# One sample per Gram matmul in four column tiles, read by the transpose straight out of PSUM, and ten tables instead of nine looked up by matmul

## The chip, the cores and the metric

One Trainium2 chip, one of its cores. The metric is the device time of one execution in microseconds (us); lower is better. Engines: TensorE (PE; its weight loads have rows of their own, PEld), VectorE (DVE), ScalarE (ACT), GpSimd (POOL), and SyncE (SP), which only issues transfers.

## What is computed

A recommendation tower over 2048 samples. Each sample has a dense vector of 128 numbers and one row out of each of 26 tables; the 27 vectors' dot products in pairs (27 x 26 / 2 = 351) are, with the dense vector, the input of a three-layer network.

```python
e = jnp.stack([tbl_0[ids[:, 0]], ..., tbl_25[ids[:, 25]]], axis=1)      # 2048 x 26 x 128
combined = jnp.concatenate([dense_features[:, None, :], e], axis=1)     # 2048 x 27 x 128
interactions = jnp.einsum('bfd,bgd->bfg', combined, combined)           # a 27 x 27 Gram matrix per sample
z = jnp.concatenate([dense_features, interactions[:, iu0, iu1]], axis=1)
h = jnp.concatenate([z, r_dense_features], axis=1)                      # 607 wide
h = jnp.maximum(h @ W_top1 + b_top1, 0.0)                               # 512
h = jnp.maximum(h @ W_top2 + b_top2, 0.0)                               # 256
y = h @ W_top3                                                          # 1
```

Ten of the tables have 1000 rows (2, 3, 6, 8, 9, 15, 22, 23, 24, 25), the others 1250 to 125000.

## The kernel before

**Tiles and units.** The samples are 16 tiles of 128, two tiles (an even and an odd one) to a unit, 8 units. Every engine has its own program, written out by hand in a fixed order; semaphores join them. There is no scheduler.

**Two ways to a table row.** A cold table's rows come by an indirect DMA that POOL issues, one per table and tile (L353), into `emb`; PE transposes them, three or four tables to a `turn(t, r)` (L397, five runs r to a tile), into the PSUM bank `t_ps`, and ACT copies them to `xT` (`copy_cold`, L764). A hot table (1000 rows) stays in SBUF in two parts, `hot_high` and `hot_low`; DVE compares the ids with the row numbers into a 0/1 matrix `onehot` (L607), and `look_up(u, i)` makes 16 matmuls of 128 x 256 for both tiles of unit u at once (L388), which ACT copies to `xT` (`copy_hot`, L755). Nine tables are hot (`HOT`), and in the units named in `LEAN` (3, 5, 7) the first of them is gathered instead. So there are 278 gathers and 69 look-ups. The three `onehot` buffers are used in turn: the matrix for one look-up waits for the end of the one three before it.

**Pace of the gathers.** `keep_pace` holds gather m of a unit until the chunk of the Gram stage or the look-up that it names is done.

**Gram.** `gram(t, c)` (L419) makes a quarter of a tile, a chunk of 32 samples, in 16 matmuls: two samples side by side are the weights (59 columns) and the moving data (54 columns), so that each result holds the two wanted 27 x 27 squares beside two unwanted ones. Two such matmuls, one in PSUM partitions 0 to 58 and one in 64 to 122, make a group of four samples. Each float32 matmul is two rows in the trace. Two buffers `g_ps` take turns by chunk; ACT and DVE copy the squares to `zg` in SBUF (L775, L630), and a chunk waits for the copies of the chunk two before. `pack(t)` then transposes `zg` on DVE in blocks of 32 x 32 (L637) and picks the pairs into `zc` (L642); `turn_z(t)` transposes these on PE (L428), ACT and DVE split them into `z_high` and `z_low` (L784, L650). The bank `t_ps` is shared by `turn` and `turn_z`, so that the next `turn` waits for both.

**Layers.** `layer(u, i)`: i from 0 to 3 is the first layer (L432 to L434, 12 matmuls each), 4 and 5 the second, 6 the last (L479). They run one or two units late, between look-ups and chunks. After the last unit, `last_layers` runs with nothing left to overlap.

**The first unit** also splits the tables, ACT into `g_ps` and DVE into `hot_low` (`bank_part`, `cut_tables`), and the first chunk waits for the last of these.

Of the kernel before, what the change touches and what calls it, by code (L numbers as in the profile page):

```python
# [14 lines left out]
HOT = (2, 3, 6, 8, 9, 22, 23, 24, 25)  # L15
# [4 lines left out]

LEAN = (3, 5, 7)
# [29 lines left out]
def dlrm_tower(nc, dense_t, cold_ids, hot_ids, hot_tables, tables, w_pairs, w_dense, w_dense2, w2, small, y):  # L51
# [7 lines left out]
    FIELDS = COLD + HOT[0:1]  # L59

    def looked(u):

        return range(1 if u in LEAN else 0, NH)

# [38 lines left out]
    PITCH = P  # L103

    WIDE = 2 * FEATS
    TALL = ROWS + FEATS
# [18 lines left out]
    with ExitStack() as ctx:  # L125
# [9 lines left out]
        idx = sb("idx", [P, TILES, NC + 1], I32)  # L135
# [5 lines left out]
        emb = sb("emb", [P, 2, NC + 1, D])  # L141
# [11 lines left out]
        zg = [sb(f"zg{a}", [P, FEATS, ROWS]) for a in range(2)]  # L153
# [26 lines left out]
        g_ps = [ps(f"g_ps{i}", [P, GROUPS, PITCH]) for i in range(2)]  # L180
# [16 lines left out]
        zg_zero = sem("zg_zero")  # L197
# [12 lines left out]
        out_act = sem("out_act")  # L210
        out_dve = sem("out_dve")
# [22 lines left out]
        def gram_out(t, j, c):  # L234

            own = g_ps[c % 2][ROWS * j:ROWS * j + FEATS, :, FEATS * (j % 2):FEATS * (j % 2 + 1)]
            to = zg[t % 2][ROWS * j:ROWS * j + FEATS, :, GROUPS * c:GROUPS * (c + 1)]
            return to, own.rearrange("r n g -> r g n")

        def dve_parts(t, c):  # L240

            return () if t % 2 and c < 2 else (2, 3)

        def dve_chunks(t, c):

            return sum(bool(dve_parts(a, b)) for a in range(t + 1) for b in range(CHUNKS) if (a, b) <= (t, c))

        def hidden_place(u, i):

            if u < UNITS - 1:  # L250
                return h_ps[:, 0:UNIT]
            if i < M1:
                return g_ps[i // 2][:, 4 * (i % 2):4 * (i % 2) + 2, :].rearrange("m a s -> m (a s)")
            return (l_ps[:, 0, :], rows_ps[:, 0:UNIT])[i - M1]
# [64 lines left out]
        def _(pool):  # L319
# [10 lines left out]
            def keep_pace(t, n):  # L330

                u = t // 2
                m = gathers(u) * (t % 2) + n
                if u == 0:
                    if m >= 10:
                        pool.wait_ge(looked_up, min((m - 10) // 3 + 1, NH - 1))
                elif m % 2 == 0:

                    k = m // 2 + 1 - (u in LEAN)
                    if k <= 2 * CHUNKS:  # L340
                        pool.wait_ge(gram_done, 2 * CHUNKS * (u - 1) + k)
                    else:
                        pool.wait_ge(looked_up, lookups(u) + min(k - 2 * CHUNKS, len(looked(u))))

            pool.wait_ge(idx_landed, 16)
            for t in range(TILES):
                for r in range(RUNS):
# [3 lines left out]
                    for n in cold_run(t // 2, r):  # L351
                        keep_pace(t, n)
                        pool.indirect_dma_start(  # L353
                            emb[:, t % 2, n, :], None, tables[FIELDS[n]][:, :],
# [4 lines left out]
        def _(pe):  # L359
# [40 lines left out]
            def gram(t, c):  # L400
                n = CHUNKS * t + c
# [95 lines left out]
            def last_layers():  # L497

                layer(UNITS - 2, M1)
                pe.wait_ge(out_act, CHUNKS * TILES)  # L500
                pe.wait_ge(out_dve, dve_chunks(TILES - 1, CHUNKS - 1))
# [15 lines left out]
            def first_unit():  # L517
# [14 lines left out]
                look_up(0, 8)  # L532
# [18 lines left out]
            for u in range(1, UNITS):  # L551
                even, odd = 2 * u, 2 * u + 1
                if u > 1:
                    look_up(u, 0)
                turn(even, 0)
                if u > 1:
                    look_up(u, 1)
                turn(even, 1)
                if u >= 2:
                    layer(u - 2, M1)  # L560
                look_up(u, 2)
                turn_z(even - 1)
                look_up(u, 3)
                if u >= 2:
                    layer(u - 2, M1 + 1)
                turn(even, 2)
                look_up(u, 4)
# [17 lines left out]
                layer(u - 1, 3)  # L585
                turn(odd, 3)
                gram(even, 2)
                turn(odd, 4)
                gram(even, 3)
                gram(odd, 0)  # L590
                gram(odd, 1)
                gram(odd, 2)
# [5 lines left out]
        def _(dve):  # L598
# [26 lines left out]
            def copy_gram(t, c):  # L625
                if t == 0 and c == 0:
                    dve.wait_ge(zg_zero, 1)
                dve.wait_ge(gram_done, CHUNKS * t + c + 1)
                for j in dve_parts(t, c):
                    last = dve.tensor_copy(*gram_out(t, j, c))  # L630
                last.then_inc(out_dve, 1)

            def pack(t):

                dve.wait_ge(out_act, CHUNKS * (t + 1))
                dve.wait_ge(out_dve, dve_chunks(t, CHUNKS - 1))
                dve.transpose(zf[:].rearrange("p (f g) -> p g f", g=FEATS), zg[t % 2][:]).then_inc(z_turned, 1)  # L637
# [27 lines left out]
            for a in range(2):  # L665
                last = dve.memset(zg[a][:], 0.0)
            last.then_inc(zg_zero, 1)
# [10 lines left out]
            for u in range(UNITS):  # L678
                even, odd = 2 * u, 2 * u + 1
                if u:  # L680
                    pack(even - 1)
                    one_hot(u, 3)
                    if u == 1:
                        cut_weights(0)
                        cut_weights(1)
                    one_hot(u, 4)
                    cut_z(even - 1)
                    one_hot(u, 5)
                    if u == 1:
                        cut_weights(2)  # L690
                        cut_weights(3)
                    one_hot(u, 6)
                    one_hot(u, 7)
                    cut_h(u - 1, 0)
                    for i in range(8, len(looked(u))):
                        one_hot(u, i)
                    cut_h(u - 1, 1)
                    if u + 1 < UNITS:
                        one_hot(u + 1, 0)
                        one_hot(u + 1, 1)  # L700
                    cut_h(u - 1, 2)
                copy_gram(even, 0)
                if u == 0:
                    one_hot(1, 1)
                elif u + 1 < UNITS:
                    one_hot(u + 1, 2)
                copy_gram(even, 1)
# [3 lines left out]
                if u:  # L711
                    cut_h(u - 1, 3)
# [263 lines left out]
```

## Time and profile before

| | |
|---|---|
| time, median of 3 runs | 382.73 us (382.37 to 382.77) |
| the profiled execution's own time | 382.38 us |
| its span in the profile | 380.6 us |
| granted clock of TensorE, mean | 0.969 |
| instructions | 9822 |
| busy: DVE, ACT | 268.8 us (71%), 191.1 us (50%) |
| copies out of `g_ps`: ACT x160, DVE x96 | 52.7 us, 36.9 us |
| memory traffic | 35.64 MB, 94 GB/s |

The span runs from the first instruction to the last; the time of an execution holds some 1.8 us more. Busy time of PE is modelled at its ends, since matmuls overlap. A granted clock of 1 is 2.4 GHz.

### The profile page before, as it was taken

To read this page: it belongs to the slowest core of one execution; us is meant where nothing else is said; L and a number is where in the kernel's file an instruction comes from. 1 tells how busy PE (TensorE), PEld (TensorE's weight loads), DVE (VectorE), ACT (ScalarE), POOL (GpSimd) and SP (SyncE) were. 2 spreads that over 40 slices of the span, in tenths; PEclk is the share of its full clock that TensorE was granted. 3 is DMA by queue.
4 is the path that set the end of the run, shared out by engine and by line. 5 is a ranking of instruction groups with operands and counts; after the bars stand their busy time and mean duration, and the time that the engine had idled before them with its cause. 6 is when DMAs were issued, how large, how long until landed. Compare 5 with 4: busy or idle time off the path is not lost.

```text
span 380.6 us, 9822 instructions
## 1 busy us (share of the span) xinstructions
PE 335.9 (88%) x4118; PEld 317.1 (83%) x4118; DVE 268.8 (71%) x275; ACT 191.1 (50%) x424; POOL 267.2 (70%) x287
## 2 busy tenths in 40 slices
PE   1997886897999999985999989996999989997896
PEld 1886785796899889984999979995899979996786
DVE  6698969979894889555796688737596698902551
ACT  1479545456633674363532674354623476254543
POOL 7777777777777777777777777777777777777000
PEclk9999899999999999999899999997699999999799
DMA  6964831333233423323224332423333241321000
GB/s 226 340 216 98 257 93 55 90 93 93 70 91 87 93 82 83 92 64 97 59 84 91 85 95 69 106 56 83 82 73 105 68 108 54 82 58 50 16 2 1
DMA packets 23012, 35.64 MB, mean 94 GB/s; under 512 B 6252, under 2 KB 16748, under 8 KB 22968
## 3 DMA queue, kind: packets, MB, share of 16 engines
q0 software_dynamic: 8896, 18.24, 18.2%
q1 hardware_dynamic: 13976, 16.77, 15.3%
q8 instruction: 33, 0.54, 0.5%
q14 instruction: 11, 0.09, 0.1%
q10 hardware_dynamic: 96, 0.00, 0.0%
HBM read 34.98 MB, written 0.01 MB: 92 GB/s over the span
## 4 chain that ended last, share of the span: by engine, by line
PE 43%; POOL 21%; issue 11%; DVE 11%; ACT 7%; DMA 4%; POOLq 0%; SPq 0%; DVEq 0%; ACTq 0%
POOL emb L353 21%; PE l_ps L388 21%; PE g_ps L419 8%; DVE onehot L607 6%; DMA emb<-in_tbl,idx 3%; PE t_ps L397 3%; ACT zg L775 3%; PE l_ps L380 3%; DVE zg L630 2%; PE h_ps L432 2%; PE h_ps L434 2%; PE h_ps L433 2%; ACT hot_high L734 1%; ACT g_ps L741 1%; PE t_ps L428 1%
## 5 line engine op out<-in xcount | busy, mean ns | idle before, releaser
L353 POOL DMA_INDIRECT emb<-in_tbl,idx x278 | 265.0, 953 | 85.0 <-issue 79.6
L607 DVE TENSOR_TENSOR onehot<-hot_idx,rows_ps 128x2048 fp32r<-128x2048 int32 x69 | 155.8, 2281 | 6.8 <-PE l_ps L380 3.1
L419 PEld LDWEIGHTS g_ps<-xT 128*59 128x59 f32 x2048 | 66.2, 145 | 17.7 <-issue 10.0
L388 PE MATMUL l_ps<-onehot,hot_low 128*128 128x256 f32 x528 | 77.8, 290 | 3.5 <-DVE onehot L607 1.6
L419 PE MATMUL g_ps<-xT 128*59 128x54 f32 x2048 | 73.0, 231 | 8.9 <-ACT zg L775 4.0
L388 PE MATMUL l_ps<-onehot,hot_high 128*128 128x256 f32 x528 | 74.7, 285 | 0.0
L388 PEld LDWEIGHTS l_ps<-onehot,hot_low 128*128 128x128 f32 x528 | 68.3, 192 | 5.3 <-ACT xT L755 2.4
L388 PEld LDWEIGHTS l_ps<-onehot,hot_high 128*128 128x128 f32 x528 | 68.8, 194 | 0.0
L764 ACT COPY xT<-t_ps 128x384 f32<-128x384 f32 (+1 forms) x80 | 47.3, 592 | 34.0 <-PE t_ps L397 33.4
L775 ACT COPY zg<-g_ps 27x216 f32<-27x216 f32 x160 | 52.7, 329 | 20.9 <-PE g_ps L419 17.1
L397 PE MATMUL t_ps<-ident,emb 128*128 128x128 f32 x278 | 46.4, 285 | 18.6 <-DMA emb<-in_tbl,idx 14.3
L755 ACT COPY xT<-l_ps 128x512 f32<-128x512 f32 (+1 forms) x37 | 25.8, 698 | 71.8 <-PE l_ps L388 69.9
L660 DVE TENSOR_TENSOR h_low<-h,h_high 128x256 fp32r<-128x256 f32 x32 | 13.6, 425 | 56.4 <-ACT h L807 56.3
L630 DVE COPY zg<-g_ps 27x216 f32<-27x216 f32 x96 | 36.9, 384 | 20.7 <-PE g_ps L419 18.4
L397 PEld LDWEIGHTS t_ps<-ident,emb 128*128 128x128 f32 x278 | 32.0, 145 | 21.9 <-issue 16.9
L432 PE MATMUL h_ps<-z_high,wz_low 128*128 128x256 f32 (+1 forms) x112 | 33.9, 303 | 1.5 <-ACT h L807 1.5
L637 DVE STREAM_TRANSPOSE zf<-zg 128x864 f32<-128x864 f32 x16 | 30.8, 1924 | 1.5
L433 PE MATMUL h_ps<-z_low,wz_high 128*128 128x256 f32 (+1 forms) x112 | 31.6, 282 | 0.0
L434 PE MATMUL h_ps<-z_high,wz_high 128*128 128x256 f32 (+1 forms) x112 | 31.5, 282 | 0.0
L432 PEld LDWEIGHTS h_ps<-z_high,wz_low 128*128 128x128 f32 (+1 forms) x112 | 21.3, 190 | 3.2 <-ACT h L807 2.2
L806 ACT ACTIVATE h_high<-h_ps,small_s 128x256 fp32r<-128x256 f32 x28 | 13.3, 476 | 19.9 <-PE h_ps L434 19.5
L433 PEld LDWEIGHTS h_ps<-z_low,wz_high 128*128 128x128 f32 (+1 forms) x112 | 21.4, 191 | 0.0
(64 smaller groups left out, 291.4 us busy)
## 6 DMA issues: line engine op xcount, KB each, us to landing
hot_idx<-in_hot_ids SPq DMA_DIRECT2D x69, 128.0 KB
stage<-in_hot_tables SPq DMA_DIRECT2D x9, 512.0 KB, 6.3
emb<-in_tbl,idx POOLq DMA_INDIRECT x278, 2.6
dT<-in_dense_t SPq DMA_DIRECT2D x8, 128.0 KB
wz<-in_W_pairs SPq DMA_DIRECT2D x1, 512.0 KB
w2s<-in_W_top SPq DMA_DIRECT2D x1, 512.0 KB
wz<-in_W_dense SPq DMA_DIRECT2D x1, 256.0 KB
wd<-in_W_dense SPq DMA_DIRECT2D x1, 256.0 KB
```

The costliest lines, as they stand in the source:

```text
L353: pool.indirect_dma_start(emb[:, t % 2, n, :], None, tables[FIELDS[n]][:, :], bass.IndirectOffsetOnAxis(ap=idx[:, t, n:n + 1], axis=0)).th ...
L388: last = pe.matmul(out, part[:, h, P * k:P * (k + 1)], picks[:, k, :], start=(part is hot_low and k == 0), stop=(part is hot_high and k == ...
L397: last = pe.transpose(bank[:, i, :], emb[:, t % 2, n, :], ident[:])
L419: last = pe.matmul(g_ps[c % 2][2 * ROWS * two:2 * ROWS * two + TALL, i, 0:WIDE], pair.rearrange("d s f -> d (s f)")[:, 0:TALL], pair[:, :, ...
L432: pe.matmul(out, w_low, x_high, start=start, stop=False)
L433: pe.matmul(out, w_high, x_low, start=False, stop=False)
L434: return pe.matmul(out, w_high, x_high, start=False, stop=stop)
L607: dve.tensor_tensor(onehot[n % ONEHOTS][:], here, rows, ALU.is_equal).then_inc(onehot_ready, 1)
L630: last = dve.tensor_copy(*gram_out(t, j, c))
L637: dve.transpose(zf[:].rearrange("p (f g) -> p g f", g=FEATS), zg[t % 2][:]).then_inc(z_turned, 1)
L764: act.copy(xT[:, t % 2, :, 1 + places[0]:2 + places[-1]], t_ps[:, 0:len(places), :].rearrange("d f s -> d s f")).then_inc(emptied, 1)
L775: last = act.copy(*gram_out(t, j, c))
```

## The change

`HOT` becomes ten tables (15 is added) in all units, and `LEAN` goes: 256 gathers and 80 look-ups, ten to a unit. `gram` takes one sample per matmul: its 32 columns of `xT` (27 and 5 of padding) are the weights, 27 columns the moving data, and four samples go to PSUM partitions 0, 32, 64 and 96. A chunk is now 32 matmuls. `g_ps` takes turns by tile, holds a whole tile's squares and nothing unwanted, and `pack` transposes straight out of it; both copies, `zg` and their semaphores go. A tile's first chunk waits for the transpose of the tile two before. The first two look-ups of a unit stand in the Gram stage of the unit before, the gathers' waits are renumbered, and `h2` shares its memory with `h1`.

```diff
-HOT = (2, 3, 6, 8, 9, 22, 23, 24, 25)
+HOT = (2, 3, 6, 8, 9, 15, 22, 23, 24, 25)
-LEAN = (3, 5, 7)
...
-        return range(1 if u in LEAN else 0, NH)
+        return range(NH)
...
-        h2 = sb("h2", [P, M2, UNIT])
+        h2 = h1
...
-        g_ps = [ps(f"g_ps{i}", [P, GROUPS, PITCH]) for i in range(2)]
+        g_ps = [ps(f"g_ps{i}", [P, P // GROUP, ROWS]) for i in range(2)]
...
-                    k = m // 2 + 1 - (u in LEAN)
-                    if k <= 2 * CHUNKS:
-                        pool.wait_ge(gram_done, 2 * CHUNKS * (u - 1) + k)
-                    else:
+                    k = m // 2
+                    if 0 < k <= 2 * CHUNKS:
+                        pool.wait_ge(gram_done, 2 * CHUNKS * (u - 1) + (min(k, CHUNKS) if u == 1 else k))
+                    elif k:
...
             def gram(t, c):
-                n = CHUNKS * t + c
...
+                    if t >= 2:
+                        pe.wait_ge(z_turned, t - 1)
-                if n >= 2:
-                    pe.wait_ge(out_act, n - 1)
-                    pe.wait_ge(out_dve, dve_chunks(*divmod(n - 2, CHUNKS)))
-                for i in range(GROUPS):
-                    s0 = GROUP * (GROUPS * c + i)
-                    for two in range(2):
-                        pair = xT[:, t % 2, s0 + 2 * two:s0 + 2 * two + 2, :]
-                        last = pe.matmul(g_ps[c % 2][2 * ROWS * two:2 * ROWS * two + TALL, i, 0:WIDE],
-                                         pair.rearrange("d s f -> d (s f)")[:, 0:TALL],
-                                         pair[:, :, 0:FEATS], start=True, stop=True)
+                for i in range(GROUPS * c, GROUPS * (c + 1)):
+                    for j in range(GROUP):
+                        sample = xT[:, t % 2, GROUP * i + j, :]
+                        last = pe.matmul(g_ps[t % 2][ROWS * j:ROWS * (j + 1), i, 0:FEATS], sample, sample[:, 0:FEATS],
+                                         start=True, stop=True)
...
             def last_layers():
...
+                    if i % 2 == 0:
+                        pe.wait_ge(z_turned, TILES - 1 + i // 2)
                     hidden_chunk(UNITS - 1, i, PQ, True, False)
                 turn_z(TILES - 1)
                 layer(UNITS - 2, M1 + 1)
+                layer(UNITS - 2, M1 + M2)
                 pe.wait_ge(z_cut, TILES)
                 last_first_part(0)
                 last_first_part(1)
-                layer(UNITS - 2, M1 + M2)
...
-            def copy_gram(t, c):
-                if t == 0 and c == 0:
-                    dve.wait_ge(zg_zero, 1)
-                dve.wait_ge(gram_done, CHUNKS * t + c + 1)
-                for j in dve_parts(t, c):
-                    last = dve.tensor_copy(*gram_out(t, j, c))
-                last.then_inc(out_dve, 1)
...
-                dve.wait_ge(out_act, CHUNKS * (t + 1))
-                dve.wait_ge(out_dve, dve_chunks(t, CHUNKS - 1))
-                dve.transpose(zf[:].rearrange("p (f g) -> p g f", g=FEATS), zg[t % 2][:]).then_inc(z_turned, 1)
+                dve.wait_ge(gram_done, CHUNKS * (t + 1))
+                dve.transpose(zf[:].rearrange("p (f g) -> p g f", g=FEATS),
+                              g_ps[t % 2][:, :, 0:FEATS].rearrange("p n g -> p g n")).then_inc(z_turned, 1)
```

In the first unit ACT splits tables 0 to 3 first instead of in the middle, and its last `bank_part` now stands behind `copy_hot(0, 4)`, which waits for the tenth look-up.

On PE, the end of a unit's Gram stage read before as follows, from the last two runs of transposes of `emb` to the next unit's first look-up (x16 is a chunk):

```order
L397 MATMUL t_ps<-ident,emb 128x128 x3
L419 MATMUL g_ps<-xT 59x54 x16
L397 MATMUL t_ps<-ident,emb 128x128 x3
L419 MATMUL g_ps<-xT 59x54 x64
L428 MATMUL t_ps<-ident,zc 128x128 x3
L419 MATMUL g_ps<-xT 59x54 x16
L388 MATMUL l_ps<-onehot,hot_low 128x256 x8
L388 MATMUL l_ps<-onehot,hot_high 128x256 x8
```

Now the same stretch of PE is (x32 is a chunk):

```order
L373 MATMUL t_ps<-ident,emb 128x128 x3
L392 MATMUL g_ps<-xT 32x27 x32
L364 MATMUL l_ps<-onehot,hot_low 128x256 x8
L364 MATMUL l_ps<-onehot,hot_high 128x256 x8
L392 MATMUL g_ps<-xT 32x27 x32
L364 MATMUL l_ps<-onehot,hot_low 128x256 x8
L364 MATMUL l_ps<-onehot,hot_high 128x256 x8
L392 MATMUL g_ps<-xT 32x27 x32
L400 MATMUL t_ps<-ident,zc 128x128 x3
L392 MATMUL g_ps<-xT 32x27 x32
```

All four chunks of the even tile stand before the last `turn`, and between the odd tile's chunks stand the next unit's first two look-ups.

On DVE, the same place read before, from the last `onehot` of the Gram stage on:

```order
L607 TENSOR_TENSOR onehot<-hot_idx,rows_ps 128x2048
L630 COPY zg<-g_ps 27x27x8 x2
L660 TENSOR_TENSOR h_low<-h,h_high 128x256
L655 TENSOR_TENSOR z_low<-dT,z_high 128x256
L630 COPY zg<-g_ps 27x27x8 x4
L637 STREAM_TRANSPOSE zf<-zg 128x27x32
L642 COPY zc<-zf 128x364
L630 COPY zg<-g_ps 27x27x8 x2
L650 TENSOR_TENSOR z_low<-t_ps,z_high 128x3x128
```

Now it reads:

```order
L581 TENSOR_TENSOR onehot<-hot_idx,rows_ps 128x2048
L626 TENSOR_TENSOR h_low<-h,h_high 128x256
L621 TENSOR_TENSOR z_low<-dT,z_high 128x256
L602 STREAM_TRANSPOSE zf<-g_ps 128x27x32
L608 COPY zc<-zf 128x364
L581 TENSOR_TENSOR onehot<-hot_idx,rows_ps 128x2048
L616 TENSOR_TENSOR z_low<-t_ps,z_high 128x3x128
```

The copies are gone, the transpose has `g_ps` as its source, and a one-hot matrix stands between it and the cut of `z`.

## Rows read from the trace of the kernel before

**Rows 1.** The page: busy us (share) xinstructions, and the chain's shares by engine.
```profile
PE 335.9 (88%) x4118; PEld 317.1 (83%) x4118; DVE 268.8 (71%) x275; ACT 191.1 (50%) x424; POOL 267.2 (70%) x287
...
PE 43%; POOL 21%; issue 11%; DVE 11%; ACT 7%; DMA 4%; POOLq 0%; SPq 0%; DVEq 0%; ACTq 0%
```

**Rows 2.** Timeline of POOL, first two gathers and last: start us, us, engine line.
```profile
3.34 1.14 POOL L353 DMA_INDIRECT emb<-in_tbl,idx  x1 [0.53 <-DMA idx<-in_cold_ids]
4.78 0.94 POOL L353 DMA_INDIRECT emb<-in_tbl,idx  x1 [0.30 <-issue]
...
351.89 0.94 POOL L353 DMA_INDIRECT emb<-in_tbl,idx  x1 [0.30 <-issue]
```

**Rows 3.** Timeline of PE: unit 6's first and last look-up; unit 7's first; a chunk.
```profile
275.07 1.22 PE L388 MATMUL l_ps<-onehot,hot_low 128*128 128x256 f32 x8
...
299.40 1.12 PE L388 MATMUL l_ps<-onehot,hot_low 128*128 128x256 f32 x8
...
301.32 0.60 PE L397 MATMUL t_ps<-ident,emb 128*128 128x128 f32 x4
...
316.43 1.21 PE L388 MATMUL l_ps<-onehot,hot_low 128*128 128x256 f32 x8
...
343.57 1.08 PE L419 MATMUL g_ps<-xT 128*59 128x54 f32 x32
344.58 0.66 PE L397 MATMUL t_ps<-ident,emb 128*128 128x128 f32 x4
```

**Rows 4.** Windows (length, then busy us and instructions): first to eighth chunk and on; unit 6.
```profile
41.29:92.80 51.51, 43.70 (x633) 40.51 (x633) 43.71 (x48) 27.63 (x67) 39.31 (x41) 1.00 0.37 102
275.07:316.43 41.36, 40.09 (x524) 38.54 (x520) 32.35 (x32) 21.16 (x51) 31.30 (x34) 1.00 0.35 86
```

**Rows 5.** Timeline of PE, two chunks cut ever later, 3 to 6 rows in.
```profile
274.06 0.31 PE L419 MATMUL g_ps<-xT 128*59 128x54 f32 x3
...
274.06 0.32 PE L419 MATMUL g_ps<-xT 128*59 128x54 f32 x4
...
274.06 0.36 PE L419 MATMUL g_ps<-xT 128*59 128x54 f32 x5
...
46.94 0.32 PE L419 MATMUL g_ps<-xT 128*59 128x54 f32 x4 [0.91 <-DVE zg L630]
...
46.94 0.34 PE L419 MATMUL g_ps<-xT 128*59 128x54 f32 x5 [0.91 <-DVE zg L630]
...
46.94 0.37 PE L419 MATMUL g_ps<-xT 128*59 128x54 f32 x6 [0.91 <-DVE zg L630]
```

**Rows 6.** Timeline of PE: one chunk, and two without a wait between them.
```profile
91.81 1.08 PE L419 MATMUL g_ps<-xT 128*59 128x54 f32 x32
94.43 1.94 PE L419 MATMUL g_ps<-xT 128*59 128x54 f32 x64 [1.55 <-DVE zg L630]
```

**Rows 7.** Timeline, other float32 matmuls: of 256 moving columns; weights alone, one moving column.
```profile
18.81 1.03 PE L380 MATMUL l_ps<-onehot,stage 128*128 128x256 f32 x4
...
18.81 1.46 PE L380 MATMUL l_ps<-onehot,stage 128*128 128x256 f32 x6
...
290.89 0.30 PEld L479 LDWEIGHTS h_ps<-small_s,h 128*128 128x128 f32 x2
...
290.89 0.97 PEld L479 LDWEIGHTS h_ps<-small_s,h 128*128 128x128 f32 x8
```

**Rows 8.** The page's groups: shapes, count, busy us, mean ns of one, idle before.
```profile
L607 DVE TENSOR_TENSOR onehot<-hot_idx,rows_ps 128x2048 fp32r<-128x2048 int32 x69 | 155.8, 2281 | 6.8 <-PE l_ps L380 3.1
...
L637 DVE STREAM_TRANSPOSE zf<-zg 128x864 f32<-128x864 f32 x16 | 30.8, 1924 | 1.5
```

**Rows 9.** Timeline, the way of one `turn_z` through PE, ACT and DVE.
```profile
283.10 0.49 PE L428 MATMUL t_ps<-ident,zc 128*128 128x128 f32 x3
...
283.62 0.48 ACT L784 CAST z_high<-t_ps 128x384 fp32r<-128x384 f32 x1 [1.76 <-PE t_ps L428]
...
284.14 0.56 DVE L650 TENSOR_TENSOR z_low<-t_ps,z_high 128x384 fp32r<-128x384 f32 x1 [0.54 <-ACT z_high L784]
```

**Rows 10.** Timeline of PE at the end: last `turn` of `emb`, last `turn_z`.
```profile
354.63 0.87 PE L397 MATMUL t_ps<-ident,emb 128*128 128x128 f32 x3 [1.33 <-DMA emb<-in_tbl,idx]
...
366.41 0.52 PE L428 MATMUL t_ps<-ident,zc 128*128 128x128 f32 x3 [0.81 <-DVE zc L642]
```

More of the change, by code:

```diff
@@ L232, in weight_chunk @@
             return w2_high[:, i - K1, :], w2_low[:, i - K1, :], w2s[:, i - K1, :]
[L234 to L246, printed above, removed]
         def hidden_place(u, i):
@@ L531, in first_unit @@
                 turn(0, 4)
-                look_up(0, 8)
+                for i in range(8, NH):
+                    look_up(0, i)
                 gram(0, 0)
@@ L561, in _ @@
                 look_up(u, 2)
+                turn(even, 1)
+                look_up(u, 3)
                 turn_z(even - 1)
-                look_up(u, 3)
                 if u >= 2:
                     layer(u - 2, M1 + 1)
+                look_up(u, 4)
                 turn(even, 2)
-                look_up(u, 4)
                 look_up(u, 5)
@@ L677, in _ @@
             one_hot(1, 0)
-            for u in range(UNITS):
-                even, odd = 2 * u, 2 * u + 1
[L680 to L707, printed above, removed]
+            one_hot(1, 1)
+            dve.wait_ge(w1_landed, 64)
+            dve.tensor_tensor(wz[:, PQ, :], wz[:, PQ, :], wd2[:], ALU.add).then_inc(wd_summed, 1)
+            cut_dense(0)
+            one_hot(1, 2)
+            pack(0)
+            one_hot(1, 3)
+            cut_z(0)
+            for u in range(1, UNITS):
+                even, odd = 2 * u, 2 * u + 1
+                pack(even - 1)
+                one_hot(u, 4)
+                one_hot(u, 5)
+                cut_z(even - 1)
+                if u == 1:
+                    for i in range(K1):
+                        cut_weights(i)
+                one_hot(u, 6)
+                one_hot(u, 7)
+                one_hot(u, 8)
+                cut_h(u - 1, 0)
+                for i in range(9, len(looked(u))):
+                    one_hot(u, i)
+                cut_h(u - 1, 1)
                 if u == 1:
@@ L765, in copy_cold @@
                          t_ps[:, 0:len(places), :].rearrange("d f s -> d s f")).then_inc(emptied, 1)
-            def copy_gram(t, c):
-                if c == 0 and t >= 2:
-                    act.wait_ge(z_turned, t - 1)
-                if c == 0 and t == 0:
-                    act.wait_ge(zg_zero, 1)
-                act.wait_ge(gram_done, CHUNKS * t + c + 1)
-                for j in range(GROUP - len(dve_parts(t, c))):
-                    last = act.copy(*gram_out(t, j, c))
-                last.then_inc(out_act, 1)
             def copy_z(t):
@@ L817, in first_unit @@
             def first_unit():
-                table_part(3)
+                for h in range(4):
+                    table_part(h)
                 bank_part(0)
@@ L832, in first_unit @@
                 bank_part(4)
+                place_dense(0)
                 copy_hot(0, 2)
@@ L921, in _ @@
             layer(UNITS - 2, M1 + 1)
-            layer(UNITS - 1, 0)
-            layer(UNITS - 1, 1)
             layer(UNITS - 2, M1 + M2)
-            for i in range(2, LAYERS):
+            for i in range(LAYERS):
                 layer(UNITS - 1, i)
@@ L945 @@
     laid["dense_t"] = dense.reshape(P // 4, 4, B // (2 * P), 2, D).transpose(2, 4, 3, 1, 0).reshape(-1, D, 2 * P)
[L947 to L950 removed]
+    laid["cold_ids"] = laid.pop("ids")[:, list(COLD)]
+    laid["hot_ids"] = ids.reshape(P, B // P, -1)[:, :, list(HOT)].transpose(1, 2, 0).reshape(
+        B // (2 * P), 2, len(HOT), P).transpose(0, 2, 1, 3).reshape(-1, 2 * P)
     rows = pair_rows()
@@ L957 @@
         _np.pad(laid[f"tbl_{f}"], ((0, P * HOT_ROWS - laid[f"tbl_{f}"].shape[0]), (0, 0))) for f in HOT])
-    for f in HOT[1:]:
+    for f in HOT:
         del laid[f"tbl_{f}"]
```

119 lines of the change are left out of this document (43 added, 76 removed).

## The prediction

> **What bounds the kernel now.** I read the page first. PE is busiest, but the chain passes through POOL and an unexplained "issue" for a third of the span [rows 1]. So the next view is POOL's timeline. The reader is to see a metronome: the second gather starts at 4.78, the 278th at 351.89 [rows 2], 276 steps in 347.1 us, 1.26 us each. Nearly all steps are 0.95 of work and 0.30 of pause whatever the other engines do; I take 1.25 for a step without a wait. After the last gather nothing but the end is left, 28.7 us. POOL's queue of 278 gathers is the bound. PE is close behind: from the first look-up of unit 6 to that of unit 7 it takes 41.36 us and idles 1.27 [rows 3, 4], against 34 x 1.25 = 42.5 for POOL. A change that takes gathers away gains only as far as PE gets faster too. So the price of a Gram chunk decides.
>
> **Fewer gathers.** 256 instead of 278 end 22 x 1.25 = 27.5 us earlier. One more look-up per unit (two more in units 3, 5 and 7) costs PE 301.32 - 299.40 = 1.92 us [rows 3]; two transposes go, 0.11 each (the difference between four and three of them, 0.60 and 0.49 [rows 3, 9]). DVE pays 2.28 for each one-hot matrix [rows 8], which it has time for once its copies are gone.
>
> **The Gram matmuls.** Now a chunk runs 32 rows of the trace in 1.94 - 1.08 = 0.86 us [rows 6]: 27 ns a row, 108 ns for a group of four samples, and with its start and end 1.01 us, 344.58 - 343.57 [rows 3]. What does one row need? Another float32 matmul streams 256 columns per row in (1.46 - 1.03)/2 = 0.215 us, 0.84 ns a column; loading 128 weight columns takes (0.97 - 0.30)/6 = 0.112 us, 0.87 ns a column [rows 7]. The 54 columns of a Gram row then need 45 ns, its 59 weight columns 51 ns. One in 27 ns is possible only if two rows run at a time, one in each of the two column tiles. The cut timelines bear that out: in one chunk the fourth row starts 0.01 after the third and the fifth 0.04 to 0.05 after that; in another the steps are 0.02 and 0.03 [rows 5]. The sum is always 54 ns and the offset is free, which is how two independent streams look. In its own tile a row thus takes 54 ns: 51 of weights and 3 more, or 45 of columns and 9 more.
>
> With one sample per matmul a row has 32 weight columns (28 ns) and 27 moving ones (23 ns), so 31 or 32 ns in its tile. No row of this trace shows four tiles. The bounds: if four streams run side by side, two rows of 31.5 per tile, 63 ns per group; if only two, 126; if a row can't come oftener than every 27 ns at all, 8 x 27 = 216. I take 63, since the streams seen are independent of each other and nothing in them points to a limit of two; 126 and 216 are rivals. A chunk is then 8 x 0.063 + 0.15 = 0.65 us.
>
> **The copies.** ACT's 160 and DVE's 96 copies go, and with them the waits of a chunk for them. The transpose reads PSUM instead of SBUF. It takes 1.92 now [rows 8]; DVE's cut of `z` reads 384 elements from PSUM in 0.56 [rows 9], no slower per element than the transpose runs, so I leave 1.92. At worst it doubles; that lies beside look-ups except once at the end, 1.9 us. Below nothing it can't go, as the elements are the same. What is late next on ACT and DVE is named under the unit.
>
> **The unit.** PE's 40.09 busy us of unit 6 [rows 4], + 1.92, - 0.22. The Gram stage there had six chunks of 1.01 and a joined pair of 1.74, 7.80; eight of 0.65 are 5.20: - 2.60. Two waits are new. The odd tile's first chunk follows the last `turn` directly and waits for ACT's copy: PE's start to ACT's end is 284.10 - 283.10 = 1.0 [rows 9], less the turn's own 0.35 gives 0.65. And the next unit's first `turn` waits for the cut of `z`, 284.70 - 283.10 = 1.6 after `turn_z` [rows 9], of which `turn_z` and one chunk cover 1.0: another 0.65 with what DVE adds. Queued behind these two on PE are chunks and look-ups, so they count. Sum: 40.09 + 1.92 - 0.22 - 2.60 + 1.30 = 40.5 us, just over POOL's 32 x 1.25 = 40.0. PE and POOL are balanced, PE a hair slower. The pace waits do not hold POOL back there: gather 2 of a unit waits for a chunk that ends 3 us before it is due.
>
> **The beginning.** The first chunk starts at 41.29 [rows 4]; it waits for the tables' split, which DVE and ACT set. One more one-hot matrix is 2.28 [rows 8], and 0.3 is my estimate for the rest, so 43.9. From there to the end of unit 1's fourth chunk it was 51.5, with 7.8 idle [rows 4]. Twelve chunks save 12 x 0.36 = 4.3, a look-up adds 1.9, transposes save 0.2, and of the idle time 5.4 goes (estimate: waits for copies, for gathers and for a one-hot matrix now made earlier): 92.8 + 2.6 - 4.3 + 1.9 - 0.2 - 5.4 = 87.4.
>
> **The end.** Six units of 40.5 bring the same point of unit 7 to 330.4. Then: `turn` and wait 1.1; three joined chunks 1.65; the even tile's `z` cut 1.6 later, at 4.35; the transpose, queued behind that cut on DVE, 1.92, at 6.3; six matmuls that now wait for the transpose and stand ahead of the last `turn_z`, 0.7, at 7.0. From the last `turn_z` to the end it was 380.6 - 366.41 = 14.2 [rows 10]; the last layer of the unit before is moved ahead of work that covered its wait for ACT, + 0.75. That is 22.0, span 352.4. The profiled execution took 382.38 with a span of 380.6, so 1.8 is added: **354.2 us**, 28.2 less than that execution; the median, 382.73, lies 0.35 above it, which I neglect.
>
> **The rivals.**
> - *POOL stays the bound.* 4.78 + 254 x 1.25 = 322.3 for the last gather, + 2.74 to its transposes [rows 2, 10] + 0.4 + 21.6: span 347, time 349. It is the floor of the forecast; it needs PE under 39.7 per unit.
> - *The tiles share a path.* Columns per group stay 108 moving and grow from 118 to 128 for weights. If the two streams already fill a common port, a group stays at 108 ns and a chunk at 1.01: 64 x 0.36 = 23 us more, less some 2 of waits then covered: 375. For it: 108 columns in 108 ns would be a round rate; against it: a lone stream moves a column in 0.84 ns [rows 7] and two of them one in 0.50, so whatever they share was not full with one, and no row shows it full with two.
> - *Only two rows at a time* (the other side). Program order gives both rows of one matmul and then the next tile's. If a row can't pass one that waits for its tile, only neighbours overlap, and a group of four matmuls takes 4 x 31.5 = 126 ns, however many tiles there are. A chunk is 1.16, the unit 40.5 + 8 x 0.51 - 0.4 = 44.2; 93.5 + 6 x 44.2 + 24.0 = 382.7, time 384.5, slower by 0.5%. From about 121 ns per group on it decides for slower. Against it: the free offset in [rows 5] does not suit a strict queue. The Trainium skill, "TensorE: Matmul & The Clock Gate" (Part 3), says that matmuls start and end strictly in program order; by that rule the time would be this rival's.
> - *Each row has its floor.* A row comes every 27 ns now; if that is the least, twice as many rows make a chunk 64 x 0.027 + 0.15 = 1.88, 64 x 1.23 = 79 more, 430. For it: 27 ns is all that the trace shows. Against it: single steps of 0.01 [rows 5]. The Trainium skill, "TensorEngine Tiling (Array Packing)" (Instruction Overhead), gives each matmul some 60 cycles of overhead up to 60 columns and warns against tiling a dimension that is already small; at 25 ns a row it would make 422.
>
> **How the numbers follow.** Four streams, with POOL or PE at the bound: 0.50, its own range 348 to 362. Shared path 0.15, two at a time 0.20 (378 to 390), a floor per row 0.12, others 0.03. I forecast 354. The range that leaves out the floor and little more is 348 to 388. Faster by over 0.2% (what a measurement of this kernel can tell from no change): all of the first, nearly all of the second, a fifth of the third, 0.70; within 0.2%: 0.05; slower 0.25.
>
> **What would show it.** POOL: 256 gathers at 1.25, the last start near 325 to 331. A lone chunk of 64 rows: starts 0.5 us apart from first to last if four stream, 1.0 if two, 1.7 with a floor. Copies out of `g_ps` gone, the transpose still 1.9. A unit of PE near 40.5. I am wrong if the rows in different tiles do not overlap, or if DVE's one-hot matrices, now 80, make PE wait in every unit.

## Result: 381.2 us, and the profile of the changed kernel

The changed kernel takes 381.24 us (median of 26 runs, 379.01 to 387.11), the kernel before 382.32 beside it (26 runs, 381.94 to 382.92). The ratio is 0.9969, 95% interval 0.9954 to 0.9984: faster by 0.3%, where 7.4% were forecast. Two of the 26 runs, 385.31 and 387.11, were in a slower state and are left out of the ratio. The profiled execution has a span of 380.2 us.

The page of the changed kernel, engines, queues, chain and groups, stands against [rows 1, 8]:

```profile
PE 340.3 (90%) x6320; PEld 319.5 (84%) x6320; DVE 254.6 (67%) x189; ACT 146.1 (38%) x269; POOL 246.4 (65%) x265
...
q8 instruction: 50, 0.82, 0.9%
...
PE 86%; issue 4%; ACT 4%; DMA 3%; DVE 3%; SPq 0%; DVEq 0%
...
L329 POOL DMA_INDIRECT emb<-in_tbl,idx x256 | 244.3, 954 | 94.8 <-issue 67.5
L581 DVE TENSOR_TENSOR onehot<-hot_idx,rows_ps 128x2048 fp32r<-128x2048 int32 x80 | 180.0, 2280 | 26.1 <-PE l_ps L364 19.9
L392 PEld LDWEIGHTS g_ps<-xT 128*32 128x32 f32 x4096 | 47.0, 113 | 31.1 <-issue 26.1
L602 DVE STREAM_TRANSPOSE zf<-g_ps 128x864 f32<-128x864 f32 x16 | 30.6, 1910 | 6.9 <-PE g_ps L392 6.8
```

POOL has left the chain, and PE holds 86% of it. The transpose out of PSUM costs what it did. The idle time ahead of the Gram's weight loads has grown: 26.1 us of it end in "issue", where PE waits for nothing that a semaphore shows. In the kernel before it was 10.0 of 17.7:

```profile
L419 PEld LDWEIGHTS g_ps<-xT 128*59 128x59 f32 x2048 | 66.2, 145 | 17.7 <-issue 10.0
...
q8 instruction: 33, 0.54, 0.5%
```

The line q8 is instructions. The changed kernel has 50 packets of 16 KB for 12,640 matmuls and weight loads of PE, the kernel before 33 for 8,236. That is 17 packets more for 4,404 instructions more, about 256 instructions to a packet and 64 bytes to an instruction.

PE's timeline in the chunk stage of unit 2 (start us, us, engine line; idle before in brackets), against [rows 3, 6]:

```profile
131.67 0.76 PE L392 MATMUL g_ps<-xT 128*32 128x27 f32 x64
132.36 0.55 PE L373 MATMUL t_ps<-ident,emb 128*128 128x128 f32 x3
132.83 0.98 PE L392 MATMUL g_ps<-xT 128*32 128x27 f32 x64
133.75 0.55 PE L373 MATMUL t_ps<-ident,emb 128*128 128x128 f32 x3
...
137.07 0.66 PE L392 MATMUL g_ps<-xT 128*32 128x27 f32 x52
138.32 0.31 PE L392 MATMUL g_ps<-xT 128*32 128x27 f32 x12 [0.60 <-issue]
138.56 0.55 PE L373 MATMUL t_ps<-ident,emb 128*128 128x128 f32 x3
139.99 0.95 PE L392 MATMUL g_ps<-xT 128*32 128x27 f32 x64 [0.88 <-ACT xT L719]
140.87 1.21 PE L364 MATMUL l_ps<-onehot,hot_low 128*128 128x256 f32 x8
...
142.96 0.45 PE L392 MATMUL g_ps<-xT 128*32 128x27 f32 x31
143.73 0.46 PE L392 MATMUL g_ps<-xT 128*32 128x27 f32 x33 [0.32 <-issue]
```

A chunk that runs undisturbed takes 132.36 - 131.67 = 0.69 us, where 0.65 were forecast. The next takes 133.75 - 132.83 = 0.92, since one step in it is 0.2 us long. The chunk at 137.07 breaks off after 52 of its 64 rows and goes on 0.60 us after PE has run dry. Of steps of over 0.15 us between the starts of two rows of one chunk (called pauses here) the trace has 27, 11.9 us together.

Nine of the 27 are longer than 0.5 us, 7.8 us together, and these follow the packets on q8: each ends 2.3 to 2.6 us after the start of one. In this trace and in those of the nine runs below that have all 64 rows in a chunk there are 86 pauses of over 0.5 us, and all 86 end 2.2 to 3.0 us after a packet's start, while the packets themselves come at uneven times. They also stand at the same places in PE's program. Counted in matmuls from the start, the first six long pauses of the changed kernel end at number 723, 1,098, 1,224, 1,981, 2,107 and 4,374; the run with the new Gram in the old order has long pauses at 723, 1,098, 1,225, 1,980, 2,108 and 4,376 among its own. The other 18 steps, of 0.16 to 0.39 us and 4.1 us together, do not follow the packets; their cause stays open.

PE's windows (length, then busy us and instructions; granted clock third from the end) from the first chunk to the end of unit 1's fourth, over the six units from there, and to the end, against [rows 4]:

```profile
47.07:94.62 47.55, 44.33 (x1027) 40.76 (x1027) 40.71 (x34) 19.91 (x40) 34.83 (x37) 0.94 0.38 97
94.62:352.95 258.33, 245.66 (x4741) 232.62 (x4740) 172.11 (x123) 92.14 (x180) 177.21 (x186) 0.99 0.32 81
352.95:380.20 27.25, 20.03 (x377) 18.78 (x377) 7.31 (x10) 7.01 (x17) 0.00 (x0) 0.87 0.02 3
```

A unit takes 258.33 / 6 = 43.06 us and not 40.5. The start is late too. ACT's and PE's timelines there:

```profile
25.53 1.01 ACT L696 CAST g_ps<-stage 128x1024 fp32r<-128x1024 f32 x1
31.56 0.64 ACT L735 COPY xT<-dT 128x256 f32<-128x256 f32 x1 [5.02 <-DMA dT<-in_dense_t]
32.00 0.63 ACT L710 COPY xT<-l_ps 128x512 f32<-128x512 f32 x1
```

```profile
32.68 2.08 PE L364 MATMUL l_ps<-onehot,hot_low 128*128 128x256 f32 x8 [3.84 <-ACT xT L710]
...
47.10 1.07 PE L392 MATMUL g_ps<-xT 128*32 128x27 f32 x64 [2.94 <-DVE hot_low L591]
```

The change also puts `place_dense(0)` ahead of the third pair's `copy_hot` in ACT's order of the first unit. ACT waits 5.02 us for the dense features, and the fifth look-up waits 3.84 us for the copy behind them.

### The profile page after: what moved, and what is told of

Same layout as the page of the kernel before. It is cut to its first block, busy times and chain, and to the rows that moved or that the text cites. A ratio compares the mean times of both kernels' runs of the same rounds, so it can differ in the third digit from the quotient of the medians.

```text
span 380.2 us, 13907 instructions
## 1 busy us (share of the span) xinstructions
PE 340.3 (90%) x6320; PEld 319.5 (84%) x6320; DVE 254.6 (67%) x189; ACT 146.1 (38%) x269; POOL 246.4 (65%) x265
## 4 chain that ended last, share of the span: by engine, by line
PE 86%; issue 4%; ACT 4%; DMA 3%; DVE 3%; SPq 0%; DVEq 0%
PE l_ps L364 39%; PE g_ps L392 14%; PE t_ps L373 9%; PE h_ps L404 6%; PE h_ps L405 5%; PE h_ps L406 5%; PE l_ps L356 2%; DMA dT<-in_dense_t 2%; DVE onehot L581 2%; PE h_ps L451 2%; PE t_ps L400 2%; ACT xT L719 1%; DMA hot_idx<-in_hot_ids 1%; ACT xT L710 1%; DVE hot_low L591 1%
## 5 line engine op out<-in xcount | busy, mean ns | idle before, releaser
L329 POOL DMA_INDIRECT emb<-in_tbl,idx x256 | 244.3, 954 | 94.8 <-issue 67.5
L581 DVE TENSOR_TENSOR onehot<-hot_idx,rows_ps 128x2048 fp32r<-128x2048 int32 x80 | 180.0, 2280 | 26.1 <-PE l_ps L364 19.9
L364 PE MATMUL l_ps<-onehot,hot_low 128*128 128x256 f32 x616 | 91.3, 291 | 7.5 <-ACT xT L710 6.9
L364 PEld LDWEIGHTS l_ps<-onehot,hot_low 128*128 128x128 f32 x616 | 80.3, 194 | 9.4 <-ACT xT L710 8.1
L364 PE MATMUL l_ps<-onehot,hot_high 128*128 128x256 f32 x616 | 87.7, 286 | 0.0
L392 PEld LDWEIGHTS g_ps<-xT 128*32 128x32 f32 x4096 | 47.0, 113 | 31.1 <-issue 26.1
L392 PE MATMUL g_ps<-xT 128*32 128x27 f32 x4096 | 56.1, 198 | 18.1 <-issue 7.7
L710 ACT COPY xT<-l_ps 128x512 f32<-128x512 f32 x40 | 31.6, 790 | 67.2 <-PE l_ps L364 62.4
L602 DVE STREAM_TRANSPOSE zf<-g_ps 128x864 f32<-128x864 f32 x16 | 30.6, 1910 | 6.9 <-PE g_ps L392 6.8
L406 PE MATMUL h_ps<-z_high,wz_high 128*128 128x256 f32 (+1 forms) x112 | 31.5, 282 | 0.0
L406 PEld LDWEIGHTS h_ps<-z_high,wz_high 128*128 128x128 f32 (+1 forms) x112 | 21.2, 189 | 0.0
```

What stands on the lines that cost most here:

```text
L329: pool.indirect_dma_start(emb[:, t % 2, n, :], None, tables[COLD[n]][:, :], bass.IndirectOffsetOnAxis(ap=idx[:, t, n:n + 1], axis=0)).then ...
L364: last = pe.matmul(out, part[:, h, P * k:P * (k + 1)], picks[:, k, :], start=(part is hot_low and k == 0), stop=(part is hot_high and k == ...
L392: last = pe.matmul(g_ps[t % 2][ROWS * j:ROWS * (j + 1), i, 0:FEATS], sample, sample[:, 0:FEATS], start=True, stop=True)
L406: return pe.matmul(out, w_high, x_high, start=False, stop=stop)
L581: dve.tensor_tensor(onehot[n % ONEHOTS][:], here, rows, ALU.is_equal).then_inc(onehot_ready, 1)
L710: act.copy(xT[:, :, :, place:place + count], l_ps[:, 0:count, :].rearrange("d h (a s) -> d a s h", a=2)).then_inc(hot_out, 1)
```

## The experiments

Two theories stood at first for the missing 27 us: PE's instruction supply with ACT's order at the start, or something in the new Gram itself (rows that share a rate, a port, POOL still in the way).

**The dense placing moved back.**

```diff
                 table_part(7)
                 bank_part(4)
-                place_dense(0)
                 copy_hot(0, 2)
                 copy_cold(0, 2)
                 table_part(8)
                 bank_part(5)
+                place_dense(0)
```

> One line of the changed kernel moved: in ACT's queue of the first unit the placing of the dense features stands behind the eighth table's parts again, where the kernel before has it, and not ahead of the copy of the third pair of look-ups. Theory (ACT's queue blocks the start): in the changed kernel ACT waits 5.0 us there for the dense features and PE's fifth look-up waits 3.84 us for the copy behind it; with the line moved the wait is gone, the first Gram chunk starts at 43.3 to 44.2 us in place of 47.1, and the time falls by 2.5 to 3.8 us, to about 378. Rival (the tables' split or the one-hot matrices set the start): the first chunk moves by less than 1 us and the time by less than 0.8 us.

Measured: 381.28 us median (376.45 to 382.03, 6 runs), ratio to the kernel before 0.9936 (0.9896 to 0.9976), profiled span 376.8. The first chunk starts at 44.10, 3.0 earlier, as the theory has it. The gain in time is between nothing and 3 us and not settled by these runs. PE's timeline in the profiled execution shows where the early start is lost again:

```profile
44.10 1.08 PE L392 MATMUL g_ps<-xT 128*32 128x27 f32 x64 [2.94 <-DVE hot_low L591]
45.11 1.12 PE L373 MATMUL t_ps<-ident,emb 128*128 128x128 f32 x4
46.16 1.08 PE L392 MATMUL g_ps<-xT 128*32 128x27 f32 x64
47.16 0.55 PE L373 MATMUL t_ps<-ident,emb 128*128 128x128 f32 x3
47.64 0.45 PE L392 MATMUL g_ps<-xT 128*32 128x27 f32 x31
50.54 0.65 PE L392 MATMUL g_ps<-xT 128*32 128x27 f32 x33 [2.45 <-issue]
```

In the changed kernel these first chunks ran at a clock of 0.5 (1.2 GHz), 1.1 us each, and none of them paused; here the third one comes at full clock and stands still for 2.45 us. By the end of unit 1's fourth chunk this execution is at 95.5 us, later than the changed kernel's 94.62.

**Half of the Gram matmuls.**

```diff
-                    for j in range(GROUP):
+                    for j in range(GROUP // 2):
```

> The changed kernel with the Gram matmuls of only two of each four samples, in column tiles 0 and 1 (the other half of the Gram matrices is left out); each tile that is used has as many rows as before, but PE has 4096 instructions fewer. Theory A (PE's instruction supply: pauses inside chunks come where PE runs through its instructions faster than they are fetched): the pauses inside chunks, 8 us in all now, are gone, a chunk still takes 0.50 us from first to last start since each tile has its 16 rows, and the time falls by 9 to 13 us, to 368 to 372. Rival B (the pauses come from something else, such as the port that gathers and copies write through): they stay, and only the 0.06 us of each of 64 chunks go, 4 us: 377. Rival C (rows of all tiles share one rate of 8 to 9 ns): a chunk falls to 0.28 us, first to last start, and with B's pauses the time is near 361.

Measured: 360.87 us (360.61 to 361.08, 4 runs), ratio 0.943 (0.9415 to 0.9444), span 359.2. Not one step of over 0.15 us is left inside a chunk; those expected to go, put at 8 us, are 11.9 by the count above. A chunk's starts span 0.504 us in every one at full clock: 16 rows of 31.5 ns in each of two tiles, so C is out. A's mechanism holds, with a gain above the 368 to 372 that it gave. The chunk, the weight loads, q8 and the windows that answer to the three above:

```profile
136.28 0.69 PE L392 MATMUL g_ps<-xT 128*32 128x27 f32 x32
...
L392 PEld LDWEIGHTS g_ps<-xT 128*32 128x32 f32 x2048 | 38.2, 114 | 19.8 <-issue 16.3
```

```profile
q8 instruction: 34, 0.56, 0.6%
```

```profile
47.87:91.23 43.36, 41.02 (x643) 38.48 (x643) 40.51 (x34) 20.03 (x40) 32.30 (x34) 0.96 0.38 94
91.23:336.67 245.44, 236.12 (x3204) 225.09 (x3205) 172.05 (x124) 91.89 (x180) 178.51 (x189) 1.00 0.34 85
336.67:359.15 22.48, 17.69 (x249) 16.60 (x249) 7.22 (x10) 7.03 (x17) 0.00 (x0) 1.00 0.01 2
```

Only 64 x 0.06 = 3.8 us of the 20.4 saved are shorter chunks. The 16 packets fewer go with exactly 4,096 instructions fewer, 256 to a packet. Of the idle time ahead of the weight loads 16.3 us still end in "issue", with no pause left: that total alone does not tell a pause.

**The new Gram alone**, in the order of the kernel before: its `gram` and `pack` as changed, all copies of `g_ps` and the tile `zg` dropped, nine tables, 278 gathers.

> The kernel before (nine tables, its own order of passes, 278 gathers) with the new Gram alone: one sample per matmul in four column tiles, turned out of PSUM, all copies of it gone. Theory (POOL's gathers bound the kernel before): POOL runs the same 278 gathers 1.25 to 1.26 us apart, the last starts near 350, and only the end gets shorter by its four chunks: 377 to 381 us, at most 5 us faster. Rival (PE with its copies' waits bounds the kernel before): the time falls by a third of a microsecond for each of 64 chunks and by its waits, to 360 or below.

Measured: 391.21 us (388.56 to 391.66, 4 runs), ratio 1.0208 (1.0181 to 1.0236), slower than either theory, neither of which had counted the pauses. The old order has four chunks in a row (the even tile's last, the odd tile's first three). PE's timeline of them in units 1 and 2:

```profile
94.15 1.72 PE L394 MATMUL g_ps<-xT 128*32 128x27 f32 x111
97.00 1.87 PE L394 MATMUL g_ps<-xT 128*32 128x27 f32 x128 [1.12 <-issue]
101.55 0.34 PE L394 MATMUL g_ps<-xT 128*32 128x27 f32 x17 [2.68 <-issue]
...
138.53 1.36 PE L394 MATMUL g_ps<-xT 128*32 128x27 f32 x90
141.70 1.81 PE L394 MATMUL g_ps<-xT 128*32 128x27 f32 x128 [1.81 <-issue]
146.52 0.75 PE L394 MATMUL g_ps<-xT 128*32 128x27 f32 x38 [3.01 <-issue]
```

Between two pauses stand exactly 128 rows, 256 instructions, one packet's worth, and two such blocks begin 101.55 - 97.00 = 4.6 and 146.52 - 141.70 = 4.8 us apart. PE runs one in 1.9. Over the whole kernel 39 steps of over 0.15 us inside chunks take 42 us. The clock follows. This is the last pause of unit 1, and what came after it (granted clock third from the end):

```profile
99.00:101.60 2.60, 0.05 (x4) 0.05 (x8) 0.00 (x0) 0.00 (x0) 1.99 (x3) 1.00 0.27 73
102.50:105.80 3.30, 3.30 (x76) 3.24 (x64) 2.85 (x3) 0.38 (x1) 2.58 (x3) 0.50 0.25 65
```

```profile
PEclk9999888999899987999699995999679996999989
```

**Nine tables, the changed order.**

```diff
-HOT = (2, 3, 6, 8, 9, 15, 22, 23, 24, 25)
+HOT = (2, 3, 6, 8, 9, 22, 23, 24, 25)
```

> The changed kernel with nine tables in all units, field 15 gathered again: 272 gathers for 256, and one look-up less per unit. Theory (in the changed kernel PE bounds, at 43.1 us per unit as measured, 1.93 of it the tenth look-up; POOL needs 34 x 1.25 = 42.5 per unit here): PE falls to 41.1 and POOL becomes the bound again at 42.5, the start is 2 to 5 us earlier as one table less is split; the last gather starts near 345 to 347 and the time is 369 to 374. Rival (a table's look-up is cheaper for the kernel than its 16 gathers, the reason for the change): the time is above that of the changed kernel, 383 to 390.

Measured: 373.74 us (372.49 to 375.32, 5 runs), ratio 0.9774 (0.9749 to 0.9798): the theory holds, and this is a version that beats both kernels by 2%. POOL's last gather starts at 342.69, where 4.78 + 270 x 1.25 gives 342.3, so POOL bounds it again.

**Other work between the chunks.** The orders of PE, ACT and DVE are changed; the core of it on PE:

```diff
                 turn(odd, 0)
-                layer(u - 1, 2)
                 gram(even, 0)
                 turn(odd, 1)
+                layer(u - 1, 1)
                 gram(even, 1)
                 turn(odd, 2)
-                layer(u - 1, 3)
+                layer(u - 1, 2)
                 gram(even, 2)
                 turn(odd, 3)
+                layer(u - 1, 3)
                 gram(even, 3)
                 turn(odd, 4)
-                gram(odd, 0)
                 if u + 1 < UNITS:
                     look_up(u + 1, 0)
+                gram(odd, 0)
...
```

> The changed kernel with the dense placing moved back (as in the run before) and PE's, ACT's and DVE's orders changed so that other work stands between chunks: each of the passes of three hidden layers between two chunks of the even tile, each early look-up ahead of a chunk of the odd tile, turn_z between its second and third and the second layer's first pass between its third and fourth. Nothing is added or left out. Theory (instructions are fetched 256 at a time and no faster than 3.4 to 4.0 us apart, so that PE starves where a stretch holds more of them): the chunk stage now has 18.6 us of PE's work for some 1240 instructions, which need 17 to 19 us, so the pauses of over 0.15 us inside chunks fall from 15 us (with the dense placing moved) to under 6 us, the clock falls less often, and the time is 366 to 373 us. Rival (a chunk's 128 instructions in 0.7 us are too dense whatever stands around it): pauses of 10 us or more stay, and the time stays within 377 to 382.

> The same with nine tables in all units (272 gathers). POOL's gathers should bound it: 4.78 + 270 x 1.25 = 342.3 for the last one and about 26 us behind it, 366 to 370 us; with fewer pauses than the nine-table form of the changed kernel (14.9 us of them, 373.7 us). Rival (PE still sets the time through its pauses): 372 to 375.

Measured: 381.12 us (379.51 to 383.76, 12 runs), ratio 0.9963 (0.9941 to 0.9985), 12.3 us of pauses, and with nine tables 374.12 (372.82 to 375.31), ratio 0.9772. Both theories missed the time, and both rivals' numbers hold: pauses of 10 us or more stay, and the times lie in 377 to 382 and in 372 to 375. Behind the first 90 us the pauses of over 0.25 us fell from 11 in the changed kernel (10 with the dense placing moved back) to 5. The waits only changed place: the 0.88 us ahead of the odd tile's first chunk and the half microsecond ahead of the next unit's first `turn` are gone, but PE now waits 0.80 us ahead of the ninth look-up, whose cover, the hidden layer, has been moved away, and 0.29 ahead of the first chunk, and a hidden layer that ends at a chunk takes 1.61 us, not the 1.50 of one that ends at a look-up, four times per unit where it was two. A unit is 42.9 us, where it was 43.06. Other orders were not tried.

**All rows in two of the four column tiles.**

```diff
-                        last = pe.matmul(g_ps[t % 2][ROWS * j:ROWS * (j + 1), i, 0:FEATS], sample, sample[:, 0:FEATS],
+                        last = pe.matmul(g_ps[t % 2][ROWS * (j % 2):ROWS * (j % 2 + 1), i, 0:FEATS], sample, sample[:, 0:FEATS],
```

> The changed kernel with all its 64 rows per chunk, but written by column tiles 0 and 1 alone (samples 2 and 3 of a group overwrite samples 0 and 1, so half of the Gram matrices is lost): as many PE instructions, each tile's row still 31.5 ns. Four-stream theory: a chunk takes 1.0 us from first to last start in place of 0.56; 64 x 0.44 = 28 us of PE work more, of which the pauses inside chunks (11.9 us) give most back, since the instructions are needed more slowly: pauses under 4 us, time 394 to 402 us. Rival (rows do not depend on their tile, all share one rate): a chunk stays at 0.56 to 0.66 us and the time at 379 to 383.

Measured: 391.19 us (389.44 to 391.88, 4 runs), ratio 1.0209 (1.0182 to 1.0235). A chunk's starts span 1.01 us, as four streams have it; the same 50 packets of instructions are needed at half the pace, and 4.3 us of pauses are left:

```profile
134.87 1.20 PE L392 MATMUL g_ps<-xT 128*32 128x27 f32 x64
```

The rival, one rate for all rows, is out. The time is below the 394 to 402 that the theory gave: the 28 us of added rows cost only 10. Of the rest, 7.6 us are pauses that are gone; the granted clock's mean rose from 0.973 to 0.993.

**No pace waits for POOL.**

```diff
-                        keep_pace(t, n)
```

> The changed kernel without the pace waits of POOL's gathers; only the waits for a free buffer are left. Theory (POOL no longer bounds; it waits 26 us for PE): the time stays within 1% of 381 us, with the gathers in bursts of four at 1.25 us. Rival (the pace waits make gathers late for PE's transposes): the time falls by 3 us or more.

Measured: 383.49 us (381.70 to 387.74, 10 runs), ratio 1.0004 (0.9988 to 1.0020). The last gather starts at 324.79 in place of 340.99, and the time does not fall: POOL does not bound the changed kernel.

```profile
324.79 0.95 POOL L328 DMA_INDIRECT emb<-in_tbl,idx  x1 [0.30 <-issue]
```

**Both costs out.** Half the Gram matmuls and the dense placing moved back, the two edits above together.

> The kernel with two of each four samples' Gram matmuls (the other half left out) and the dense placing moved back: both costs that the prediction's sum lacked are taken out together. Theory (what was missed is the supply of PE's instructions and ACT's wait at the start, and nothing else of size): the first chunk starts near 44.9, 3.0 us earlier than with the half Gram alone, and the time is 356.5 to 358.5 us, within 1.2% of the 354.2 that were forecast. Rival (an earlier start is given back later, as with the dense placing moved alone): 360 to 361.

Measured: 357.27 us (355.69 to 357.96, 5 runs), ratio 0.9323 (0.9304 to 0.9343), the first chunk at 43.66, earlier than the 44.9 expected, and no pause. The time is as the theory has it, 0.9% above the 354.2 that were forecast.

**The order alone**, with the gathers and look-ups of the kernel before:

```diff
-HOT = (2, 3, 6, 8, 9, 15, 22, 23, 24, 25)
+HOT = (2, 3, 6, 8, 9, 22, 23, 24, 25)
+LEAN = (3, 5, 7)
...
-        return range(NH)
+        return range(1 if u in LEAN else 0, NH)
...
```

> The new Gram and the changed kernel's order of passes with nine tables and the lean units 3, 5 and 7: the same 278 gathers and 69 look-ups as the kernel before and as the run with the new Gram alone (391.2 us), so what differs from that run is the order in which PE, ACT and DVE take the passes. Theory (POOL bounds it, and the order that puts a turn or a look-up between two chunks saves PE's pauses): the last gather starts at 4.78 + 276 x 1.25 = 350 and the time is 379 to 383, with under 20 us of pauses inside chunks against 44. Rival (the pauses come with the number of instructions, in any order): 388 to 392.

Measured: 380.40 us (379.91 to 381.26, 6 runs), ratio 0.9948 (0.9932 to 0.9963), 13.2 us of pauses, both as the theory has it. The last gather starts at 351.24, 1.5 us later than 4.78 + 276 x 1.25. The same instructions in the old order took 391.2: the order is worth 11 us.

**Ten tables, one look-up less in six units**, with the dense placing moved back and LEAN = (2, 3, 4, 5, 6, 7).

> The changed kernel with ten tables, the dense placing moved back, and one look-up less (and two gathers more) in each of the units 2 to 7: 268 gathers. Balance theory: POOL's queue would end its gathers at 4.78 + 266 x 1.25 = 337.3, with 28 to 31 us behind it 367; PE by its units saves 6 x 1.93 = 11.6 of 381.2, 369.6 at most; the time is 366 to 371, below the 373.7 of nine tables in all units. Rival (the start with ten tables and pauses in the stages of chunks cost more than four gathers): 373 to 376.

Measured: 373.66 us (372.95 to 376.81, 6 runs), ratio 0.9796 (0.9764 to 0.9828): the rival. The last gather starts at 341.13, 3.8 later than POOL alone would have it, and PE has 12.4 us of pauses; that these hold POOL back is argued, not shown. It ties with nine tables. Ten tables with the old Gram were not tried.

## Why the prediction was wrong, point by point

| stretch, us | forecast | changed | half the rows | both out |
|---|---|---|---|---|
| start of the first chunk | 43.9 | 47.1 | 47.9 | 43.7 |
| to the end of unit 1's fourth | 43.5 | 47.6 | 43.4 | 44.5 |
| six units | 243.0 | 258.3 | 245.4 | 245.6 |
| to the end | 22.0 | 27.3 | 22.5 | 22.5 |
| span | 352.4 | 380.2 | 359.2 | 356.2 |

*What bounded before*: borne out. With the new Gram, the new order and the same 278 gathers the last gather still starts at 351.2, and the time is 380.4; with 272 it starts at 342.7, and the time is 373.7.

*Four streams, 63 ns per group*: right in mechanism and size. With two tiles a chunk's starts span 0.504 us, with all rows in two tiles 1.01, with four 0.564; the forecast was 0.5. A chunk is 0.69 for 0.65. Of the Trainium skill, "TensorE: Matmul & The Clock Gate" (Part 3), the rule of matmuls in program order was made a rival that would have taken 384.5. In a chunk of the changed kernel the rows start in fours, 7 ns apart, and the next four 31.5 ns after the last four, each row before the last has ended. A row's record does not name its tile, so whether rows start in program order no run here shows; what the three chunk lengths show is that the order does not keep four tiles from running side by side. The time near the rival's has another cause.

*Transpose out of PSUM 1.92 us*: right, 1.91. *Copies gone*: right.

*The unit, 40.5 us*: this is the step that failed. It priced the row and not what feeds it: the supply of PE's instructions had no term in the sum. The kernel before could not show its cost, as it has not one step of over 0.15 us inside a chunk. The new Gram doubles PE's Gram instructions to 128 per chunk, and the chunk uses them up in 0.69 us, 5 ns each, where a block of 256 comes only every 4.6 to 4.8 us when PE waits for it. With half the rows a unit is 40.9, not 43.06. Of these 2.15 us, 8 x 0.06 = 0.5 are shorter chunks; the other 1.65 agree with 8.1 us of pauses over the six units, 1.35 a unit (0.5 of it in the short steps that follow no packet), and one stretch of 3.4 us at half clock, 0.3 a unit. About 0.4 of the miss is left. Two look-ups now stand between chunks, each 142.96 - 140.87 = 2.1 us and not 1.92, 0.35 together. The two new waits, put at 1.30, are 0.88 for ACT's copy and 0.58 ahead of the next `turn`, 1.46; the chunk of 0.63 there gives as much back.

That the cause is the supply rests on these findings. The pauses end in nothing that a semaphore shows. All pauses of over 0.5 us end 2.2 to 3.0 us after an instruction packet starts, and in four chunks in a row they stand one packet's worth of instructions apart. They vanish when PE has a third fewer instructions, and fall from 11.9 to 4.3 us when the same ones are needed at half the pace. No trace shows the store of instructions itself, and the steps of under 0.4 us, 4.1 of the 11.9 us, vanish with half the rows too but are not tied to a packet, so for these the supply is argued, not shown.

*The beginning, 43.9*: failed by 3.2, in the estimate of 0.3 "for the rest". The move of `place_dense(0)` in ACT's order was overlooked; moved back, the chunk starts at 44.1. From there to the end of unit 1's fourth chunk 4.1 more are lost, and none of it with half the rows (1.0 when the start is moved back as well).

*The end, 22.0*: 22.5 with half the rows; 27.3 in the changed kernel, with one pause of 1.2 us and then 6.8 us at half clock.

*POOL near 325 to 331 at its last gather*: it was 341.0, since its pace waits follow PE; without them 324.8.

None of the rivals was what happened. That the range held the time is luck: it reaches to 388 only for rivals that did not occur.

The Trainium skill, "Trainium Architecture — The Big Picture" (The software stack), has the instruction streams moved to each engine when the program is loaded. The traces here show 50 packets of 16 KB of kind instruction on a queue during the execution, so the measurement decides: PE's instructions come while it runs.

## What to carry to other kernels

Count an engine's instructions per microsecond, not only its columns: a matmul split into smaller tiles may run four abreast and still gain nothing, once its instructions are used up faster than they come. An estimate of the limit here, from the blocks of 256: 256 / 4.7 = 54 of PE's instructions per us when it starves, 256 / 3.4 = 75 at the closest packets. From the first to the eighth chunk of units 1 to 6 the runs held 46 per us with half the rows, without a pause; 62 to 64 with all rows in two tiles, with 4.3 us of pauses in the whole run; and 65 to 77 in the changed kernel, with 11.9. The sign in a profile is a long pause inside a run of equal matmuls that ends in "issue", with a constant number of rows between pauses; the line of instruction packets gives the size of a block. The total of "issue" ahead of weight loads is no such sign, as it was 16.3 us without a pause. And read each engine's order in the diff for a moved wait: what stands behind it in the queue is delayed by all of it.

## What the runs showed of the hardware

- 32-column float32 tiles run four abreast: rows start 7 ns apart in fours, one four every 31.5 ns, 64 rows in 0.564 us.
- PE's instructions come in blocks of 16 KB, 256 instructions. Starved, PE gets one in 4.6 to 4.8 us; the starts of these packets are never closer than 3.3 us in any trace here, and in the chunk stages of the changed kernel 3.4 to 5.8 us apart. A long pause ends 2.2 to 3.0 us after the start of a packet.
- The granted clock falls behind such pauses as behind other waits: it was 0.5 for some 60 us in the run with 42 us of pauses, and for 7 us in the run without pauses whose start was moved back.
